# Attention of an adaptive-norm block: maxima alternate between two PSUM places, scores and turned-back sums share one

## The edit

Jobs of the maxima alternate between `pb[0]` and `pb[2]`, units and turns alike, by their number in `jobs`; job k waits for what evicts job k-2. Scores and turned-back sums all use `pb[1]`, and each waits for the eviction of the one just before it. The instructions of each engine, their number and their order are the same before and after; only places and waits differ.

```diff
         def turn_bank(kind, which):
-            return pb[1 + turn_of[kind, which] % 2]
+            return pb[1]
+
+        def unit_bank(k):
+
+            return pb[2 * (k % 2)]
 
         def bank_free(eng, kind, which):
 
-            at = turn_of[kind, which] - 2
+            at = turn_of[kind, which] - 1
...
-                if k:
-                    if jobs[k - 1][0] == "unit":
-                        pe.wait_ge(s["max_red"], units_of[k])
+                if k >= 2:
+                    if jobs[k - 2][0] == "unit":
+                        pe.wait_ge(s["max_red"], units_of[k - 2] + 1)
                     else:
-                        pe.wait_ge(s["qm_ready"], turns_of[k])
+                        pe.wait_ge(s["qm_ready"], turns_of[k - 2] + 1)
+                to = unit_bank(k)
                 if kind == "turn":
                     pe.wait_ge(s["mx_ready"], turns_of[k] + 1)
                     for g2 in range(G2):
-                        last = mm(pb[0][:, g2 * P:(g2 + 1) * P], mx[:, g2, :], identb[:, :], start=True, stop=True)
+                        last = mm(to[:, g2 * P:(g2 + 1) * P], mx[:, g2, :], identb[:, :], start=True, stop=True)
...
```

More of the change, by code:

```diff
@@ L844, in max_job @@
                     for hh in range(2):
-                        place = pb[0][:, hh * 512 + m * w:hh * 512 + (m + 1) * w]
+                        place = to[:, hh * 512 + m * w:hh * 512 + (m + 1) * w]
                         last = mm(place, qa[64 * hh:64 * hh + KR, par, bb, g0 + m, :], kall[64 * hh:64 * hh + KR, batch(s_, bb), g0 + m, c0:c0 + w],
@@ L850, in max_job @@
                         for hh in range(2):
-                            last = mm(pb[0][:, hh * 512 + (m + 1) * w - P:hh * 512 + (m + 1) * w], identb[:, :], maskb[:, :], start=False, stop=True, skip_group_check=True)
+                            last = mm(to[:, hh * 512 + (m + 1) * w - P:hh * 512 + (m + 1) * w], identb[:, :], maskb[:, :], start=False, stop=True, skip_group_check=True)
                 last.then_inc(s["max_lg"], 1)
@@ L1223, in max_job @@
                     v.wait_ge(s["mT_done"], turns_of[k] + 1)
-                    V.tensor_tensor(qm[:, par, bb, :, :].rearrange("p g n -> p (g n)"), qa[:, par, bb, :, :].rearrange("p g n -> p (g n)"), pb[0][:, :],
+                    V.tensor_tensor(qm[:, par, bb, :, :].rearrange("p g n -> p (g n)"), qa[:, par, bb, :, :].rearrange("p g n -> p (g n)"), unit_bank(k)[:, :],
                                     ALU.add).then_inc(s["qm_ready"], 1)
@@ L1230, in max_job @@
                 v.wait_ge(s["max_lg"], units_of[k] + 1)
-                V.reduce_max(mraw[:, bb, :, g0:g0 + count, c0 // 512], pb[0][:, :].rearrange("p (e n) -> p e n", e=2)[:, :, 0:count * w].rearrange("p e (m n) -> p e m n", n=w),
+                V.reduce_max(mraw[:, bb, :, g0:g0 + count, c0 // 512], unit_bank(k)[:, :].rearrange("p (e n) -> p e n", e=2)[:, :, 0:count * w].rearrange("p e (m n) -> p e m n", n=w),
                              AX.X).then_inc(s["max_red"], 1)
```

## The computation

```python
logits = jnp.einsum('bhqd,bhkd->bhqk', q, k) * scale
causal_mask = jnp.triu(jnp.full((s, s), -jnp.inf, dtype=logits.dtype), 1)
probs = jax.nn.softmax(logits + causal_mask, axis=-1)
L = jnp.eye(s, dtype=probs.dtype) - jnp.tril(probs, -1)
rhs = jnp.diagonal(probs, axis1=-2, axis2=-1)[..., None] * v
A = jax.scipy.linalg.solve_triangular(L, rhs, lower=True)
attn_output = A.transpose(0, 2, 1, 3).reshape(b, s, HID)
return attn_output @ Wd.T + bd
```

## The kernel as it stood

| | us |
|---|---|
| median of 3 runs | 2177.54 (2174.32 to 2178.51) |
| the profiled execution | 2178.26 |
| its span, first to last instruction | 2176.2 |
| TensorE matmuls busy | 1554.8 (71%) |
| VectorE busy | 1641.2 (75%) |
| ScalarE busy | 546.9 (25%) |
| GpSimd busy | 163.8 (8%) |

### One profiled run, no edit

How to read it: one execution, slowest core, us unless ns; L and a number is a source line. 1 busy time by engine, 2 the same in 40 slices (tenths; PEclk the granted TensorE clock), 3 DMA queues, 4 the chain that set the end, 5 groups by cost and what they waited for, 6 DMA issues and landing times.

```text
span 2176.2 us, 49870 instructions
## 1 busy us (share of the span) xinstructions
PE 1554.8 (71%) x21856; PEld 1057.2 (49%) x21856; DVE 1641.2 (75%) x3738; ACT 546.9 (25%) x787; POOL 163.8 (8%) x137
## 2 busy tenths in 40 slices
PE   5852566667867777778778788577696876869676
PEld 4432344334535445445445356346464554646456
DVE  5963777887686786776776854688888989888886
ACT  2001122221322332323333444121212212122220
POOL 1001111110011001100110101000000000000000
PEclk9765555655555655655655766678797978879787
DMA  4587222230220220120202203100000000000000
GB/s 142 116 171 131 57 57 57 57 57 9 58 49 29 38 55 24 38 50 9 50 28 31 48 4 99 30 1 1 6 6 1 6 1 6 2 6 6 1 6 6
DMA packets 130498, 84.30 MB, mean 39 GB/s; under 512 B 100711, under 2 KB 118249, under 8 KB 125801
## 3 DMA queue, kind: packets, MB, share of 16 engines
q1 hardware_dynamic: 130280, 81.11, 16.8%
HBM read 31.54 MB, written 49.28 MB: 37 GB/s over the span
## 4 chain that ended last, share of the span: by engine, by line
DVE 45%; PE 32%; issue 12%; SPq 4%; POOL 2%; DMA 2%; ACT 1%; ACTq 0%; DVEq 0%; POOLq 0%
DVE mraw L1231 10%; DVE zb L1279 7%; DVE tb L1274 7%; PE pb L1000 5%; PE pb L1025 4%; PE pb L1014 3%; DVE r L1416 3%; PE pb L895 3%; PE pb L846 2%; PE pb L915 2%; DVE iv L1343 2%; DVE hoty L1412 2%; PE pb L925 2%; POOL cst L552 2%; PE pb L992 2%
## 5 line engine op out<-in xcount | busy, mean ns | idle before, releaser
L1231 DVE TENSOR_REDUCE mraw<-pb 128x2 f32<-128x1024 f32 (+3 forms) x304 | 354.4, 1166 | 155.7 <-PE pb L851 111.8
L846 PE MATMUL pb<-kall,qa 48*128 48x512 bf16 (+3 forms) x768 | 164.3, 466 | 231.0 <-DVE mraw L1231 198.1
L631 ACT ACTIVATE et<-pb 128x1024 f32<-128x1024 f32 x224 | 228.3, 1023 | 309.5 <-PE pb L862 308.0
L1274 DVE TENSOR_TENSOR tb<-cst,zb 128x31 f32<-128x31 f32 (+15 forms) x496 | 195.3, 394 | 73.9 <-POOL cst L552 61.3
L1279 DVE TENSOR_TENSOR zb<-zb,tb 128x31 f32<-128x31 f32 (+15 forms) x496 | 195.7, 395 | 13.5
L895 PE MATMUL pb<-et,a_all 128*9 128x128 f32 x3584 | 201.8, 364 | 2.5 <-ACT et L631 1.9
L846 PEld LDWEIGHTS pb<-kall,qa 48*128 48x128 bf16 x768 | 37.9, 109 | 293.1 <-DVE mraw L1231 249.1
L1014 PE MATMUL pb<-r,hoty 128*128 128x64 bf16 x3072 | 123.2, 207 | 65.9 <-DVE r L1416 54.0
L862 PE MATMUL pb<-qm,kall 50*128 50x128 bf16 x2304 | 157.3, 279 | 0.7 <-ACT ed L631 0.7
L1014 PEld LDWEIGHTS pb<-r,hoty 128*128 128x128 bf16 x3072 | 117.9, 107 | 76.8 <-DVE r L1416 56.9
L1025 PE MATMUL pb<-up_s,su 128*128 128x128 f32 x1024 | 134.0, 288 | 0.0
(11 more groups left out here) (187 smaller groups left out, 2259.1 us busy)
## 6 DMA issues: line engine op xcount, KB each, us to landing
ed_d<-ed SPq DMA_DIRECT2D x32, 1024.0 KB, 4.5
cst<-ed_d SPq DMA_DIRECT2D x128, 64.0 KB, 5.1
qs_d<-qkp SPq DMA_DIRECT2D x48, 128.0 KB, 2.4
ks_d<-qkp SPq DMA_DIRECT2D x48, 128.0 KB, 2.4
qa<-qs_d SPq DMA_DIRECT2D x64, 96.0 KB, 2.6
kall<-ks_d SPq DMA_DIRECT2D x8, 672.0 KB, 22.4
xin<-L_attn_hidden_states SPq DMA_DIRECT2D x4, 512.0 KB, 8.0
out<-xs SPq DMA_DIRECT2D x8, 256.0 KB, 2.2
```

What stands on the lines that cost most here:

```text
L631: nc.scalar.activation(dst, src, ACT.Exp, scale=SCALE).then_inc(s["exp_done"], 1)
L846: last = mm(place, qa[64 * hh:64 * hh + KR, par, bb, g0 + m, :], kall[64 * hh:64 * hh + KR, batch(s_, bb), g0 + m, c0:c0 + w], start=True, ...
L1231: V.reduce_max(mraw[:, bb, :, g0:g0 + count, c0 // 512], pb[0][:, :].rearrange("p (e n) -> p e n", e=2)[:, :, 0:count * w].rearrange("p e ...
L1274: V.tensor_tensor(tb[:, 0:u, 0:w], xb[:, par, j:j + 1, u:].broadcast_to([P, u, w]), zb[:, 0:u, j:j + 1].broadcast_to([P, u, w]), ALU.mult) ...
```

## Forecast, written ahead of the run

In the attention stage neither engine is full; TensorE and VectorE wait in turn over the one place of the maxima. Terms of -50, +7 and +5 made -38 us, from 2177.54 to 2139 us, range 2097 to 2172.

## Timing with the edit

Change in run time: -2.7%.

The changed kernel takes 2116.33 us (median of four runs, 2112.8 to 2118.09) against 2175.93 us (2172.43 to 2178.51) for the kernel before on the same chip: a ratio of 0.9729, with a 95% interval from 0.9704 to 0.9754. The profiled execution took 2116.53 us (span 2114.5).

The account below looks back on a forecast made before the run.

Parts of the forecast that it names:

- Two places, first term: Blocks 3 to 7, 43 passes where TensorE and VectorE both stood: a second place for maxima gains 30 us.
- the pass of the earlier trace rows: At 928.16 us: TensorE stood 1.77 us for a reduction, then VectorE 0.93 us for that unit; a second place removes this.
- Second term: Blocks 3 to 7, passes with the solver: a lead TensorE brings along shortens VectorE's waits, 20 us, between 0 and 32.
- the second kind: Passes where TensorE is full and VectorE stands; 55 waits, 68 us, in blocks 3 to 7, shrinking only by TensorE's lead.
- The solver's sums: Blocks 3 to 7: VectorE waits 53.0 us for them; some 20 counted only in the forecast's fast end, 2101 us.
- One place for scores and sums: Last step costs 7 us (5.7 to 9.7); turned-back sums and scores behind them cost 5 us (0 to 15).
- the slower rival: Blocks 3 to 7: scores wait for ScalarE, so the exponential becomes what a pass ends on; 2214 us, chance 0.10.
- Blocks 0 to 2: From 203 to 562 us: TensorE waits 71.7 us for reductions, yet the stretch keeps its length within 5 us.
- The turns: Blocks 3 to 7: TensorE's wait of 26.3 us for negated maxima ahead of turns stays, whatever the place.
- The clock: Blocks 3 to 7: left as it is; a granted clock leaving 0.59 by more than 0.04 would show the forecast wrong.
- the no-change rival: Attention stage: the lead is of no use and gains only offset the one place's 12 us; 2177 us, chance 0.08.

Follow-up runs that it names:

- double units: Changed kernel and kernel before, each with every unit's masked-free matmuls issued twice into the same place: 2150.87 and 2223.57 us.
- both additions: Changed kernel with two places for scores and turned-back sums in the last step and the first sequence's turn one unit later: 2101.39 us, ratio 0.9669.

## Looking back

### Why the prediction was right, and where its sizes were not

**Two places, first term** (30 us, the lesser of the two engines' idle times in the 43 passes in which both stood). The passes were the right ones: all 43 are gone. The size was not. The lesser of the two is VectorE's idle time ahead of that very unit. But TensorE, once it has stood, is late for all that follows it, the solver's blocks and the next unit too, and VectorE waits for those later: in the pass of the earlier trace rows 0.93 us counted as 1.96, beside TensorE's 1.77. TensorE's idle time in such passes is the better measure. It was 23.2 us in 16 passes with one place beside the solver, 39.5 in 31 with one place beside the inverse, 55.2 in 41 with scores in one place and maxima as before; the stretch was 30, 53 and 75 us longer than that of the changed kernel. That is 1.3 to 1.4 us for each. The pair with double units, where the scores' places differ as well, comes out like it: 66.2 us in 55 passes, and 778 - 694 = 84 us. That the factor would hold in another kernel is not shown. The lesser of both, 28 us in the last of these, would have given a little over a third.

**Second term** (the lead, 20 us). VectorE's waits of the second kind did fall by 23 us, from 68 to 44.7, but not by the mechanism that I named: without any unit in store at the solver's start the time is the same. The reading behind it was wrong too: I had put all 55 waits in the passes that the solver fills, but 34 of them, 31 of the 68 us, lie outside the solver, beside the inverse or just behind it. With one place beside the inverse alone they are back, 70.3 us in 58 waits; with one place beside the solver alone they are 50.5 us in 37. So they go mostly with the place beside the inverse, as the far end of the delays of the first term would. That is shown for the pass of the earlier trace rows and argued for the rest; a lead that TensorE gains within the solver's passes was not tested by itself. So the step that failed is the division of the gain into a local part and a lead. Both together were put at 50, at most 62, and measured 75: the time lies within the forecast range because the range was 75 us wide, not because this term was sized well.

**The solver's sums.** I left VectorE's wait for them (53.0 us) out of the sum and took 20 of it into the lower end alone. It fell by 8.6. With one place beside the solver alone it is 51.7 us, with one place beside the inverse alone 46.5: it goes mostly with the place beside the solver.

**One place for scores and sums.** Last step: 7 forecast, 8 measured in the changed kernel, 7 with this part alone; the rhythm of 1.73 us was that of the low clock, and so near the upper end of 9.7. In blocks 3 to 7: 5 forecast, 7 measured. Scores wait 3.3 us and turned-back sums 4.8 us for exponentials there, far under the 30 that would have spoken for the slower rival.

**Blocks 0 to 2.** Within 5 us, as put down: 1 us less in the changed kernel, 5 less for the second place of the maxima alone.

**The turns.** I had written that TensorE's wait of 26.3 us ahead of turns stays, whatever the place. It rose to 50.0, and moving the turn took off at most 12 us.

**The clock.** I had called it a sign against me if the clock of blocks 3 to 7 left 0.59 by more than 0.04; it went to 0.64. As a sign it was badly chosen: a kernel at 0.64 was 30 us slower than another at 0.64, and three steps at an unchanged clock gave their full part. The rule of the Trainium skill on PSUM places (TensorE: Matmul & The Clock Gate, "A second HAM failure mode: psum-queue depth-cycling") connects the cycling of places, with short idle times between groups, to a clock that swings. Here the kernel that cycles through more places for its maxima idles less and has the higher clock, 0.64 against 0.59. But idle time alone doesn't order the clocks of these runs: with one place in the solver's passes TensorE stands 160 of 691 us at 0.64, with one place beside the inverse 152 of 714 us at 0.58. What sets the clock of this stretch stays open. The kernel of the Trainium skill's same page for which double-buffering PSUM "gave no further gain" ("HAM oscillation — how this bites in real kernels") was the no-change rival; this kernel gained 2.7%.

**The sum.** 75 gained, 7 and 8 lost: 60, beside the 59.6 measured; the forecast had 50, 5 and 7.

### What to carry to other kernels

Where a producer and a consumer share one buffer, look for the passes in which both stand; but take for the gain of a second buffer the idle time of the engine that is behind in the following work, not the lesser of the two, since its delay is handed on. In these kernels the stretch grew by 1.3 to 1.4 times that. A long wait in passes where the other engine is full (71.7 us here) is worth almost nothing. And where a second buffer is taken from another use, look for the stretch in which that use has nothing else to hide behind: giving it back there was worth 9 us by the stretch and 12 by the ratios.

### What was not expected of the hardware

In the last step a wait of 0.15 us for each chunk went together with a low clock from 1222 to 1257 us. Two stretches of the changed kernel:

```profile
1229.00:1236.00 7.00, 6.41 (x104) 3.19 (x100) 6.42 (x18) 4.19 (x5) 1.12 (x2) 0.50 0.01 2
1236.00:1243.00 7.00, 6.41 (x104) 3.23 (x100) 6.45 (x17) 4.19 (x5) 0.00 (x0) 0.50 0.01 2
```

and of the kernel with two places in that step:

```profile
1223.00:1230.00 7.00, 7.00 (x104) 4.60 (x104) 2.08 (x6) 3.61 (x5) 3.90 (x4) 0.53 0.01 2
1230.00:1237.00 7.00, 6.21 (x164) 3.60 (x152) 6.38 (x19) 6.60 (x8) 0.40 (x1) 1.00 0.01 2
```

In the second kernel TensorE was busy for all of 7.00 us, nearly all of it at the low level (1.2 GHz; the mean is 0.53), and then had the high one (2.4 GHz); in the first, busy 6.41 of 7 us, it stayed low. So a short wait did not only cost its own length; with it went a rhythm of 1.73 us in place of 1.03. It is no chance of one execution: in all nine profiles of kernels with one place in this step a dozen exponentials in a row stay 1.73 us apart, and in all five with two places they are some 1.03 us apart from the sixth at the latest. But it is no rule either: with one place the clock rose later in the same step, and from 1171 to 1199 us of the kernel before TensorE was busy 26.99 of 28 us at 0.50 throughout.

The work behind the attention stage, the same in all kernels, took from 774.2 us (the kernel before with double units) to 783.3 (the changed kernel with both additions), counted from the end of the last inverse, in the profiled executions. Differences of single profiled spans under some 8 us were therefore read from the stretches, and not from the whole.
